# Moving batch 0's products and bounds between VectorE and GpSimd, and reordering VectorE's and ScalarE's turns in a fused WKV, attention and FFN kernel

## The edit

In batch 0 GpSimd multiplies the exponentials by v, and VectorE makes the bounds of the keys and of the sums with u. The conditioning input is loaded ahead of the vectors, and only the decays and the gain of the first wkv are made ahead of the first gate. One pair of forward scans is moved behind `first_gate(1)`. ScalarE sends the row of maxima before the second ternary weight, and makes the third ternary weight in the first turn. In the turns the first wkv is finished ahead of the forward scans, the input of the FFN is computed once and its high half taken by ScalarE (`high_input`), and the high half of the last group is ScalarE's too (`last_low` waits for it). In the tail the last group's halves are made tile by tile.

```diff
--- before.py
+++ after.py
@@ -251,18 +251,6 @@
-            def bound_keys():
...
-            def bound_sums(c):
...
@@ -284,6 +272,8 @@
             nc.gpsimd.memset(ones_pad[:, PAIR:PAIR + HD], 0.0).then_inc(v_ones, 1)
+            values_of_keys(0)
+            extra_products(0, 0)
             pool.wait_ge(blank, 3)
@@ -301,10 +291,6 @@
             extra_products(0, 1)
-            bound_keys()
-            pool.wait_ge(vec_in, 16)
-            bound_sums(1)
-            bound_sums(0)
             values_of_keys(2)
@@ -429,6 +415,12 @@
 
+            def high_input(b):
+                for ct in range(CT):
+                    act.wait_ge(x2_done, 2 * b + ct + 1)
+                    nc.scalar.activation(x2_hi[:, ct, :], x2[:, ct * T:(ct + 1) * T],
+                                         ACT.Copy).then_inc(x2hi_done, 1)
             def silu_up(b, e):
@@ -441,10 +433,11 @@
                     act.wait_ge(down_done, NG * b + g - 1)
-                nc.scalar.activation(hid_hi[:, g % 2], hid[:, g % 2], ACT.Copy).then_inc(hidhi_done, 1)
+                nc.scalar.activation(hid_hi[:, g % 2], hid[:, g % 2],
+                                     ACT.Copy).then_inc(hidhi_done if g < NG - 1 else last_hi, 1)
+            act.dma_start(cond_b[:, :, :], cond_d.partition_broadcast(P)).then_inc(cond_in, 16)
             act.dma_start(vec[:, :], vec_d).then_inc(vec_in, 16)
-            act.dma_start(cond_b[:, :, :], cond_d.partition_broadcast(P)).then_inc(cond_in, 16)
             log_and_exp()
@@ -496,10 +489,13 @@
                     tanh_x1(f)
+                    high_input(f)
                     if b == 1:
                         copy_values(b)
-                    if more and b + 1 >= 2:
+                    if more:
                         sigmoid_x_by_tanh(b + 1)
+                    if b == 1:
+                        ternary_weights(2)
                     for e in range(ET):
@@ -507,6 +503,7 @@
                     log_and_exp()
+                    high_hidden(f, NG - 1)
                     exp_probs(b, 0)
@@ -524,23 +521,22 @@
                     if more:
+                        first_reciprocal(1, b)
                         high_halves(b + 1, 0)
-                        first_reciprocal(1, b)
                 else:
...
                     ternary_weights(0)
+                    minus_maxima(0)
                     ternary_weights(1)
                     key_exp(2)
-                    minus_maxima(0)
-                    ternary_weights(2)
-                    key_exp(3)
                     exp_probs(0, 0)
...
                     exp_probs(0, 3)
+                    key_exp(3)
                     exp_probs(0, 4)
@@ -564,6 +560,18 @@
         def _(dve):
+            def bound_keys():
+                dve.wait_ge(k_in, 16)
+                nc.vector.tensor_scalar(k_top[:, :, :], k_t[:, 2:B].rearrange("p b c t -> p b (c t)"), CLAMP, None,
+                                        ALU.min).then_inc(k_top_done, 1)
+            def bound_sums(c, tiles=range(CT)):
+                for ct in tiles:
+                    u = V_U + 2 * c + ct
+                    nc.vector.tensor_scalar(uk_top[c][:, :, ct * T:(ct + 1) * T], k_t[:, 2 - c:B, ct, :],
+                                            vec[:, u:u + 1], CLAMP, ALU.add, ALU.min).then_inc(uk_top_done[c], 1)
             def clamp_keys(b):
@@ -580,11 +588,11 @@
 
-            def forward(c, b, half):
+            def forward(c, b, half, tiles=range(CT)):
                 if b:
                     dve.wait_ge((wkv1_done, wkv2_done)[c], b)
                 scan_ready(b, half)
-                for ct in range(CT):
+                for ct in tiles:
                     d = decay[:, 2 * c + ct, b, :].broadcast_to([P, T])
@@ -692,12 +700,11 @@
                     dve.wait_ge(tanh1_done, 2 * b + ct + 1)
-                    nc.vector.scalar_tensor_tensor(x2_hi[:, ct, :], x2[:, part], 1.0, wkv2[:, b, part],
-                                                   ALU.add, ALU.mult).then_inc(x2hi_done, 1)
+                    nc.vector.scalar_tensor_tensor(x2[:, part], x2[:, part], 1.0, wkv2[:, b, part],
+                                                   ALU.add, ALU.mult).then_inc(x2_done, 1)
+            def low_input(b):
                 dve.wait_ge(x2hi_done, 2 * b + 2)
-                nc.vector.scalar_tensor_tensor(x2[:, :], x2[:, :], 1.0, wkv2[:, b, :],
-                                               ALU.add, ALU.mult).then_inc(x2_done, 1)
-                dve.wait_ge(x2_done, b + 1)
                 nc.vector.tensor_tensor(flat(x2_lo[:, :, :]), x2[:, :], flat(x2_hi[:, :, :]),
@@ -744,13 +751,29 @@
 
-            def last_halves(b):
-                dve.wait_ge(hid_done, ET * (b + 1))
+            def last_low(b):
+                dve.wait_ge(last_hi, b + 1)
                 dve.wait_ge(down_done, NG * b + 2)
-                nc.vector.tensor_copy(hid_hi[:, 1], hid[:, 1]).then_inc(last_hi, 1)
-                dve.wait_ge(last_hi, b + 1)
                 nc.vector.tensor_tensor(hid_lo[:, 1], hid[:, 1], hid_hi[:, 1], ALU.subtract).then_inc(last_lo, 1)
+            def tail_halves(e):
+                f, i = B - 1, e % EG
+                dve.wait_ge(hid_done, ET * f + e + 1)
+                dve.wait_ge(down_done, NG * f + 2)
+                nc.vector.tensor_copy(hid_hi[:, 1, i], hid[:, 1, i]).then_inc(last_hi, 1)
+                dve.wait_ge(last_hi, B + i)
+                nc.vector.tensor_tensor(hid_lo[:, 1, i], hid[:, 1, i], hid_hi[:, 1, i],
+                                        ALU.subtract).then_inc(last_lo, 1)
+            def tail_low(g):
+                f = B - 1
+                dve.wait_ge(hidhi_done, (NG - 1) * f + g + 1)
+                if g >= 2:
+                    dve.wait_ge(down_done, NG * f + g - 1)
+                nc.vector.tensor_tensor(hid_lo[:, g % 2], hid[:, g % 2], hid_hi[:, g % 2],
+                                        ALU.subtract).then_inc(hidlo_done, 1)
 
@@ -763,7 +786,8 @@
                     dve.wait_ge(fwd_done[0], 4 * b + (2 if half else 4))
-                    dve.wait_ge(prod_done[0], b + 1)
+                    if not half:
+                        dve.wait_ge(prod_done[0], b + 1)
                     with_extra, summed = (den_extra, den_sum) if half else (fwd_extra[0], sum_done[0])
@@ -781,14 +805,9 @@
             clamp_keys(0)
-            dve.wait_ge(ek_done, 1)
-            nc.vector.tensor_tensor(ek[0][:, 0, :], ek[0][:, 1, :], flat(k_t[:, 0]), ALU.mult).then_inc(ekv_done, 1)
-            clamp_extra(0, 0)
             dve.wait_ge(cond_in, 16)
             nc.vector.tensor_reduce(tsum[:, :], cond_b[:, :, :], AX.X, ALU.add).then_inc(tsum_done, 1)
-            dve.wait_ge(ex_done[0], 1)
-            nc.vector.tensor_tensor(extra[0][:, 0, :], extra[0][:, 1, :], flat(k_t[:, 0]),
-                                    ALU.mult).then_inc(prod_done[0], 1)
+            clamp_extra(0, 0)
             dve.wait_ge(expt_done, 1)
@@ -796,27 +815,35 @@
             nc.vector.tensor_scalar(gain[:, 0, :, 0], tf[:, :], -0.2, -0.8, ALU.mult, ALU.add).then_inc(gain_done, 1)
+            dve.wait_ge(half_done, 1)
+            dve.wait_ge(decayw_done, 1)
+            for i in range(2):
+                nc.vector.tensor_scalar(decay[:, i, :, 0], half_tf[:, :], decay_w[:, i:i + 1], None,
+                                        ALU.mult).then_inc(decay_done, 1)
+            dve.wait_ge(decay_done, 2)
+            dve.wait_ge(gain_done, 1)
+            dve.wait_ge(tails_zero, 2)
+            first_gate(0)
             nc.vector.tensor_scalar(gain[:, 1, :, 0], tf[:, :], -0.1 * X_SCALE, -0.4 * X_SCALE,
                                     ALU.mult, ALU.add).then_inc(gain_done, 1)
-            dve.wait_ge(half_done, 1)
-            dve.wait_ge(decayw_done, 1)
-            for i in range(4):
+            for i in range(2, 4):
                 nc.vector.tensor_scalar(decay[:, i, :, 0], half_tf[:, :], decay_w[:, i:i + 1], None,
...
             dve.wait_ge(gain_done, 2)
-            dve.wait_ge(tails_zero, 2)
-            first_gate(0)
             clamp_extra(1, 0)
...
                 backward(1, 0, half)
+            bound_sums(0)
+            bound_sums(1, (0,))
             low_halves(0, 1)
             clamp_extra(0, 1)
             low_halves(0, 0)
-            for half in (1, 0):
-                forward(1, 0, half)
+            bound_sums(1, (1,))
+            bound_keys()
+            forward(1, 0, 1)
 
@@ -829,7 +856,10 @@
                     if more:
-                        forward(0, b + 1, 0)
+                        forward(0, b + 1, 0, (0,))
+                    low_input(f)
+                    if more:
+                        forward(0, b + 1, 0, (1,))
                     maxima(b, 0)
@@ -852,16 +882,17 @@
                     gate(f, 7)
-                    last_halves(f)
                     if more:
                         bound_denominator(0, b + 1)
+                    last_low(f)
+                    if more:
```

(41 more changed lines are left out.)

## The computation

```python
def bi_wkv(r, k, v, w, u, time_emb):
    tf = sigmoid(sum(time_emb, -1))[:, None, None]
    decay = exp(-exp(w))[None, :] * (0.5 + 0.5 * tf[:, :, 0])
    ek = exp(minimum(k, 30)); ekv = ek * v
    # scans over the tokens: a = a*decay + ekv, b = b*decay + ek
    nf, df = scan forward;  nb, db = scan backward
    euk = exp(minimum(u + k, 30))
    num = nf + nb - ekv + euk * v
    den = df + db - ek + euk
    return sigmoid(r) * (num / maximum(den, 1e-8)) * (0.8 + 0.2 * tf)

x = x + attention(bi_wkv(x, f, f, w, u, cond))     # 16 causal heads of 16, softmax, w_qkv, w_out
x = x + ffn(bi_wkv(x, f, f, w2, u2, cond))         # silu(x @ up.T) * (x @ gate.T) @ down.T
# up, gate and down are first made ternary: clip(round(W / mean|W|), -1, 1) * mean|W|
```

## Where the time went without the edit

| what | value |
|---|---|
| time, median of 2 runs | 181.8 us (181.76 to 181.84) |
| the profiled execution | 183.24 us, span 181.5 us |
| busy | TensorE 148.8 us (82%), VectorE 156.3 (86%), ScalarE 114.7 (63%), GpSimd 51.0 (28%) |
| mean granted clock of TensorE | 0.97; 0.83 in 20 to 30 us, 0.80 in 38 to 44, 0.68 in 44 to 51, 1.00 elsewhere |
| VectorE's block `first_gate(0)` | 9.63 to 20.33 us, 10.7 us |
| VectorE's block `first_gate(1)` | 38.01 to 51.03 us (then `bo_v` to 51.10), 13.1 us |
| turns of batches 1, 2 and 3, as windows of the trace | 61.4 to 99.4, 99.4 to 136.1, 136.1 to 160 us |
| GpSimd busy from 38 to 44 us | 5.73 of 6.00 us |

### Profiler output for the unedited kernel

The page is one execution under the profiler, slowest core; times in us unless marked ns, Lnnn a source line. Parts: engine busy times, 40 slices in busy tenths (PEclk is TensorE's granted clock), DMA queues, the critical chain, the costliest instruction groups (busy, mean ns, idle before and its releaser), DMA issues. The chain is left out here.

```text
span 181.5 us, 3815 instructions
## 1 busy us (share of the span) xinstructions
PE 148.8 (82%) x1544; PEld 97.8 (54%) x1544; DVE 156.3 (86%) x262; ACT 114.7 (63%) x181; POOL 51.0 (28%) x49
## 2 busy tenths in 40 slices
PE   0009598964999989999799789997998999997991
PEld 0009483331347756764476357744774676785880
DVE  0799959999998979999998999999769999986672
ACT  2639766998778743489357634793593448885550
POOL 8700033999600049440000094400002223000000
PEclk9999879995699999999999999999999999999999
DMA  4999213000000400000132000000420000010001
GB/s 107 357 429 428 98 58 116 4 0 2 0 5 0 157 20 0 0 5 0 52 99 85 0 4 0 2 4 0 148 87 0 0 5 4 4 61 2 0 4 58
DMA packets 5706, 10.91 MB, mean 60 GB/s; under 512 B 760, under 2 KB 4024, under 8 KB 5304
## 3 DMA queue, kind: packets, MB, share of 16 engines
q1 hardware_dynamic: 5400, 10.52, 15.2%
q10 hardware_dynamic: 288, 0.14, 0.5%
HBM read 6.43 MB, written 1.05 MB: 41 GB/s over the span
## 5 line engine op out<-in xcount | busy, mean ns | idle before, releaser
L245 POOL TENSOR_TENSOR extra<-extra,k_t 128x512 f32<-128x512 f32 x7 | 8.9, 1270 | 84.3 <-DVE fwd L589 41.7
L676 DVE TENSOR_REDUCE row_max<-wide 128x4 f32<-128x1024 f32 (+1 forms) x24 | 28.7, 1215 | 0.2 <-PE wide L1039 0.2
L437 ACT ACTIVATE silu<-attn_ps,up_scale 128x256 f32<-128x256 f32 x24 | 11.3, 474 | 24.6 <-PE attn_ps L986 22.1
L399 ACT ACTIVATE probs<-wide 128x1024 f32<-128x1024 f32 x24 | 24.0, 1021 | 3.9 <-PE wide L1064 3.4
L589 DVE TENSOR_TENSOR_SCAN fwd<-decay,ek 128x256 f32<-128x256 f32 x32 | 21.1, 705 | 0.0
L601 DVE TENSOR_TENSOR_SCAN bwd<-ek,decay 128x255 f32<-128x255 f32 x32 | 21.1, 708 | 0.0
L270 POOL TENSOR_TENSOR hid_lo<-hid,hid_hi 128x512 f16<-128x512 f32 x9 | 12.4, 1381 | 14.3 <-ACT hid_hi L444 14.3
L1184 PE MATMUL wide<-ones 128*128 128x128 f32 x24 | 4.7, 383 | 14.0 <-DVE fwd L776 14.0
L986 PE MATMUL attn_ps<-x_lo,w_tern 128*128 128x256 f16 x96 | 13.9, 273 | 1.2 <-DVE x_lo L701 1.2
L986 PE MATMUL attn_ps<-x_hi,w_tern 128*128 128x256 f16 x96 | 14.3, 274 | 0.0
L1034 PE MATMUL wide<-mask_qk,identity_b 128*128 128x256 bf16 (+1 forms) x48 | 11.0, 311 | 3.2 <-DMA stack<-halves 1.5
(11 more groups left out here) (144 smaller groups left out, 341.3 us busy)
## 6 DMA issues: line engine op xcount, KB each, us to landing
stack<-halves SPq DMA_DIRECT2D x24, 128.0 KB, 2.1
w_raw<-wup_d SPq DMA_DIRECT2D x1, 1024.0 KB, 11.5
w_raw<-wgate_d SPq DMA_DIRECT2D x1, 1024.0 KB, 13.3
w_raw<-wdown_d SPq DMA_DIRECT2D x1, 1024.0 KB, 15.2
out_d<-x_t SPq DMA_DIRECT2D x4, 256.0 KB, 2.3
wqkv<-wqkv_d SPq DMA_DIRECT2D x1, 768.0 KB, 7.2
k_t<-k_d SPq DMA_DIRECT2D x1, 768.0 KB, 8.6
x_t<-x_d SPq DMA_DIRECT2D x1, 768.0 KB, 10.0
```

Of the source, the lines that this page charges most:

```text
L399: nc.scalar.activation(probs[:, j, :], flat(wide[j % 2][:, :, :]), ACT.Exp, scale=SOFTMAX_SCALE).then_inc(prob_done, 1)
L437: nc.scalar.activation(silu[:, e % 2], up, ACT.Silu, scale=up_scale[:, 0:1]).then_inc(silu_done, 1)
L676: nc.vector.tensor_reduce(out, src, AX.X, ALU.max).then_inc(max_done, 1)
```

## Expected

The prediction took VectorE, busy 86% of the span, to bound the kernel. From 181.8 us it took 3.4 for batch 0 (1.5 + 0.5 + 2.2 - 1.3, about 0.5 slack) and 1.2 for turns: 177.2 us, range 175.3 to 179.4.

## On the chip

Slower: a run takes 3.9% more time than it did.

The changed kernel takes 189.12 us (median of 11 runs, 187.57 to 189.81) against 181.78 us before (10 runs): a ratio of 1.0392, with a 95% interval from 1.0354 to 1.0431. It was forecast at 177.2 us. The execution of the kernel before that was traced took 183.24 us, 1.5 us more than the median, so the two traces show 5.7 us of the 7.3 us that the times differ.

What follows compares the result with a forecast made beforehand.

Steps and rivals of the forecast that it cites:

- The first scan comes 1.5 us earlier: Batch 0: two products with v (0.69 us each) leave VectorE ahead of the first scan, four small operations move later: 1.5 us.
- The three filler matmuls ahead of the first projection: Batch 0, TensorE, where its clock averaged 0.83: fillers may bring a further 0.5 us up to the maxima.
- The bounds cost 2.5 us on VectorE: Batch 0: bounds cost VectorE some 2.5 us, but fit in waits of 1.2 and 0.6 us and room from moved scans.
- The overlap with GpSimd's bounds goes: Batch 1's block: without GpSimd's 10.9 us of bounds alongside VectorE, it should lose about 2.2 us.
- The pair of scans moved behind batch 1's gate: Scans moved behind batch 1's gate leave room for the bounds ahead and cost 1.3 us there.
- The row of maxima before the second ternary weight: Batch 0, ScalarE's order: sending this row first lets ScalarE follow; no size of its own.
- The turns win 1.2 us: Turns: recomputation and cast leave VectorE, earlier wkv; each gets about 0.6 minus 0.3, batch 2's about 1, last 0.2; total 1.2.
- About 0.5 us for slack used: Batch 0: an extra gain of about 0.5 us added to the sum up to the first turn.
- The way to the other side: If each turn waits 1.5 us for ScalarE's added work and bounds find no room: 182.5 us; no separate chance given.

## Review

### Why the prediction was wrong

The forecast was 177.2 us (175.3 to 179.4), and the kernel took 189.12 us, 3.9% more than the 181.78 us before.

**The main cause** lies ahead of the first turn, where 5.8 us are lost in the traces, and it is the order and the place of work there. The largest part is the bounds on VectorE (the minima of the keys, and of the keys plus u, which GpSimd made before). Three of them stand ahead of the low halves that the scores wait for, and GpSimd's products of the same moment slow them to 3.50 us. TensorE then idles 2.52 us for the low halves, and its granted clock is 0.67 from 28 to 38 us in place of 1.00, so VectorE waits 1.56 us ahead of the first row of maxima and 0.71 us ahead of the second. With the bounds moved behind the low halves the kernel took 186.15 us, a ratio of 1.018 in place of 1.039; with GpSimd's products held until three bounds were done, 186.06 us; in both the clock of that stretch was 1.00. What the clock costs by itself was not tried apart. Two further causes are separate from it. With the two small loads in their old order it took 187.24 us, and with the moved pair of scans back ahead of the maxima 186.77 us. With all three placements put back the ratio was 1.0108, and with the bounds back on GpSimd besides 0.9992: within that interval (0.9952 to 1.0033) these four things are the whole slowdown. The shares by single removal (loads 1.4, bounds 2.1, scans 1.6 points, each uncertain by about 0.7) don't rank these three, and they add up to more than the three together; the bounds' return to GpSimd is worth 1.2 points more, which makes them the largest.

Step by step:

- *The first scan comes 1.5 us earlier, since two products and four small operations leave VectorE ahead of it.* Wrong in sign: the first scan starts at 11.54 us, not 9.63. The step summed what VectorE no longer does and passed over the loads and over what GpSimd's products would do to VectorE. The exchange of the two loads made the keys land 6.2 us after their issue instead of 4.3, and the vectors 7.0 instead of 4.5, and VectorE's first operation started 1.89 us later. From there to the first scan it took 3.95 us in place of 3.93: VectorE waits 0.73 us for an exponential that needs the vectors, and an operation on 128x4 elements takes 1.04 us beside GpSimd's product instead of 0.17, which uses up what was saved. The exchange alone, on the kernel before, cost 0.9% (183.75 us beside runs of 181.80; ratio 1.0092, 1.0052 to 1.0131). The Trainium skill says, in DMA: Bandwidth & Descriptors, section Queues, rings and completion order, that each DMA engine takes turns between the queues that have work, a packet at a time. The traces fit this so far, that a 128 KB load at the head of ScalarE's queue delays a load on SyncE's queue; none of them shows the turns themselves. And with the loads in order the first scan came at 9.86 us: VectorE then waits 0.54 us for the conditioning input, and the operation on 128x4 elements still takes 1.05 us.
- *The three filler matmuls ahead of the first projection bring 0.5 us.* The direction fits the traces and the size was too small, though the matmuls were not tried apart: from the first wkv to ScalarE's first high half it takes 2.23 us in place of 3.43, at a granted clock of 1.00 in place of 0.83 from 20 to 30 us. But this gain ends at VectorE, which was busy with the bounds: the high half started at 24.56 us and its low half at 29.23.
- *The bounds cost 2.5 us on VectorE, but lie in waits of 1.2 and 0.6 us and in the room left by the moved scans.* This is the step that failed most. The waits were for high halves that follow the projection, which is faster after the change, so they are gone. The bounds took 4.9 us, not 2.5. At the 0.43 us for 512 elements that the estimate started from, their 3584 elements come to 3.0; the rest is mostly GpSimd, since the high half that ended VectorE's wait also releases GpSimd's products. And they were placed ahead of the low halves that the scores need, and VectorE takes its operations in program order: its first low half started at 29.23 us, 3.8 us after its high half was ready. Behind the low halves the bounds take 3.2 us; with the loads and the scans put back besides, the maxima still start 1.9 us later than before the change, and with the bounds on GpSimd 1.0 us earlier.
- *The overlap with GpSimd's bounds goes, 2.2 us off batch 1's gate.* The mechanism held and the term was oversized: 11.6 us for 13.0, so 1.4. With the bounds back on GpSimd the gate took 13.0 us again. The Trainium skill says, in SBUF — State Buffer, section Who interferes with whom, that VectorE and GpSimd share one pair of ports, held for a whole instruction, and that `tensor_scalar` in its faster modes and instructions with two inputs in SBUF contend for it. The traces agree that they collide, and moving the bounds made a new collision: three bounds took 3.50 us beside two products and 1.52 us without them.
- *The pair of scans moved behind batch 1's gate costs 1.3 us.* Undersized: moved back, it gave 2.3 us (186.77 us). It is also what frees the buffer for the exponential of batch 3's keys. That exponential waits 3.35 us, and two tiles of probabilities wait behind it. With it moved back, the stretch from the first maximum to the first residual takes 2.7 us less.
- *The row of maxima before the second ternary weight lets ScalarE follow.* It could not: the maxima were late, and ScalarE idled 2.37 us before that row. With loads, low halves, scans and bounds all put back the row was out at 37.57 us (40.75 before the change), but VectorE is never idle from there to the first residual and paces that stretch, and the time is that of before.
- *The turns win 1.2 us.* The forecast's own terms (0.3, about 1 and 0.2) make 1.5, not 1.2. The turns and the tail win 0.4: they lose 0.41, win 1.12 and lose 0.31 us. The size for the second turn was met by luck. The wait of 1.18 us for ScalarE that the earlier wkv was to shorten is 1.30 us after the change, since ScalarE now makes a reciprocal ahead of that high half and waits 1.58 us for VectorE there. What fell is VectorE's work in that turn, from 32.99 to 31.87 us, with its waits at 3.37 us for 3.24 (two of 0.30 and 0.46 us are gone, and one of 0.77 us came). In each turn VectorE waits 0.77 to 0.86 us for ScalarE's table load and cast, so the cast that left it (0.43 to 0.71 us) saves nothing. The last turn and the tail lose 0.3 instead of gaining 0.2: in the tail alone (from the last reciprocal's first product to the last operation, 17.36 us before and 17.59 after) two operations on halves now stand ahead of the last gate; this was not tried apart.
- *About 0.5 us for slack used* was added to the gain of batch 0 with no row behind it, and no run shows it. In all, batch 0 was to reach the first turn 3.4 us earlier and reached it 5.8 us later.
- *The way to the other side* named ScalarE's extra work, together with bounds that find no room (182.5 us). The bounds found none, that half came true; ScalarE held up one stretch, but through one wait on VectorE, not through its amount of work. The chance given to slower by over 2% was 0.03, far too small for a change that reorders three in-order engines at once.

### What to carry to other kernels

Before work is moved into an engine's idle time, ask what that idle time waits for and what else the same event releases: here it released GpSimd's products, and the wait itself was about to shrink. On an in-order engine put fillers behind the operations that others wait for, and follow each moved operation to the buffers it frees. The order of small loads at the start is part of the critical path; change it only by itself.

### What the runs showed that was not expected

- A load of 128 KB issued 0.43 us ahead of one of 8 KB, on ScalarE's queue, delays a 256 KB load on SyncE's queue: 5.6 to 6.2 us from issue to landing in the five traces with this order, 4.1 to 4.5 us in the five traces with the other. The vectors land after 7.0 to 7.5 us in place of 4.3 to 4.7. That it delays the load on the other queue is shown by the exchange alone, which took the kernel before from 181.80 to 183.75 us.
- An operation of VectorE on 128x4 elements took 1.05 us beside a product on GpSimd, and 0.17 us without one.
- Holding an engine back sped the kernel up: a wait added to GpSimd took 2 points off the ratio.
- Late low halves on VectorE went with a lower clock on TensorE: it idled 2.52 us for them, and was then granted 0.50 from 32 to 38 us. With the bounds behind the low halves it idled 0.23 us at that place, with GpSimd's products held 1.21 us, and both had 1.00.
